# Householder step: order of the norm product and the signed beta, of two ScalarE sums, and the place of a wait

### What is the reference?

```python
def _L1_gnn_ref(features, A, W1, b1, W2, b2):
    deg = jnp.sum(A, axis=0) + jnp.sum(A, axis=1) - jnp.diagonal(A)
    d_inv_sqrt = jnp.where(deg > 0, jax.lax.rsqrt(deg), 0.0)
    L = jnp.diag(deg) - A
    L_norm = d_inv_sqrt[:, None] * L * d_inv_sqrt[None, :]
    _, U = jnp.linalg.eigh(L_norm)
    agg = jnp.einsum('mn,bnd->bmd', U.T, features)
    h = jax.nn.relu(agg @ W1 + b1)
    out = h @ W2 + b2
    return jnp.einsum('nm,bmd->bnd', U, out)
...
x = _layernorm(x + _L0_gnn_ref(x, adj, ...), axis=-1)
x = _layernorm(x + _L1_gnn_ref(x, adj, ...), axis=-1)
x = _layernorm(x + _L2_gnn_ref(x, ...), axis=-1)
x = _layernorm(x + _L3_gnn_ref(x, adj, ...), axis=-1)
```

### What does the change do?

In the step on VectorE the product with the norm (minus_bv) is issued ahead of the signed beta; it waits for the norm and for half_turned, and beta behind it for the sign test (flipped). The reciprocal comes in front of the pivot's correction. The wait for y stands in front of diff in all steps; it stood in front of the dot with y for q below 64, and in front of the reciprocal from 64 on. The dot waits for the pivot. On ScalarE the tail sum comes before the quarter sum in all steps, and one semaphore, raised by the quarter sum, stands for both.

```diff
@@ -289,20 +288,13 @@
 
             for k in range(NSTEP):
                 q = k + 1
-
-                def quarter():
-                    act.wait_ge(sumsq_done, k + 1)
-                    act.activation(sumsq[:, :], sumsq4[:, :], ACT.Copy, scale=0.25).then_inc(sumsq_set, 1)
-
                 act.wait_ge(x_ready, k + 1)
                 if q < SUMS_ON_VECTOR:
                     act.activation(junk_a[:, q:N], xrow[k % 2][:, q:N], ACT.Square, scale=2.0, accum_out=sumsq4[:, :])\
                         .then_inc(sumsq_done, 1)
-                    quarter()
-                act.activation(junk_t[:, q + 1:N], xrow[k % 2][:, q + 1:N], ACT.Square, accum_out=tail[:, :])\
-                    .then_inc(tail_done, 1)
-                if q >= SUMS_ON_VECTOR:
-                    quarter()
+                act.activation(junk_t[:, q + 1:N], xrow[k % 2][:, q + 1:N], ACT.Square, accum_out=tail[:, :])
+                act.wait_ge(sumsq_done, k + 1)
+                act.activation(sumsq[:, :], sumsq4[:, :], ACT.Copy, scale=0.25).then_inc(tail_and_sum_set, 1)
                 if k % RESCALE == RESCALE - 1:
                     act.wait_ge(w_ready, k + 1)
                     act.activation(prod[:, 1:2], prod[:, 2:3], ACT.Copy, scale=inv_gam[:, k:k + 1]).then_inc(prod_set, 1)
@@ -832,10 +824,12 @@
                     v.wait_ge(B_updated, k)
                 own(v.scalar_tensor_tensor(dxs[:, q:N], Bm[:, q:N], 1.0, x_q, ALU.mult, ALU.mult, accum_out=prod[:, 0:1]))
                 v.wait_ge(hh_own, at_g)
-                own(v.scalar_tensor_tensor(half_turned, at_most, -0.5, pivot, ALU.add, ALU.mult))
-                v.wait_ge(tail_done, k + 1)
+                at_half = own(v.scalar_tensor_tensor(half_turned, at_most, -0.5, pivot, ALU.add, ALU.mult))
+                v.wait_ge(tail_and_sum_set, k + 1)
                 at_signs = own(v.scalar_tensor_tensor(flipped, tail[:, :], NONE, at_most, ALU.is_le, ALU.not_equal))
                 v.wait_ge(norm_done, k + 1)
+                v.wait_ge(hh_own, at_half)
+                at_bv = own(v.scalar_tensor_tensor(minus_bv, norm2[:, :], half_turned, sumsq[:, :], ALU.mult, ALU.subtract))
                 v.wait_ge(hh_own, at_signs)
                 ins = v.scalar_tensor_tensor(beta, flipped, -0.5, norm2[:, :], ALU.add, ALU.mult)
                 beta_made = (beta_set, k // RESCALE + 1) if rescale else (hh_own, own_count + 1)
@@ -843,22 +837,15 @@
                     ins.then_inc(beta_set, 1)
                 else:
                     own(ins)
-                v.wait_ge(sumsq_set, k + 1)
-                at_bv = own(v.scalar_tensor_tensor(minus_bv, norm2[:, :], half_turned, sumsq[:, :], ALU.mult, ALU.subtract))
+                v.wait_ge(hh_own, at_bv)
+                own(v.reciprocal(minus_c, minus_bv))
                 v.wait_ge(*beta_made)
-                own(v.tensor_tensor(pivot, pivot, beta, ALU.subtract))
-                v.wait_ge(hh_own, at_bv)
-                if q >= Y_BEFORE_NORM:
-                    v.wait_ge(y_done, k + 1)
-                at_c = own(v.reciprocal(minus_c, minus_bv))
+                at_pivot = own(v.tensor_tensor(pivot, pivot, beta, ALU.subtract))
+                v.wait_ge(y_done, k + 1)
                 if rescale:
                     v.wait_ge(prod_set, k // RESCALE + 1)
                 at_diff = own(v.scalar_tensor_tensor(diff, BQ[:, :, q], beta, prod[:, 0:2], ALU.mult, ALU.subtract))
-                if q >= Y_BEFORE_NORM:
-                    v.wait_ge(hh_own, at_c)
-                else:
-                    v.wait_ge(y_done, k + 1)
-                    v.wait_ge(hh_own, at_c)
+                v.wait_ge(hh_own, at_pivot)
                 at_step = own(v.scalar_tensor_tensor(junk_v[:, q:N], y, minus_c, x_q, ALU.mult, ALU.mult, accum_out=step_y))
                 if k % RESCALE == RESCALE - 2:
                     own(v.reciprocal(gam_rep[:, k + 1:k + 2], inv_gam[:, k + 1:k + 2]))
```

More of the change, by code:

```diff
@@ L41 @@
 SUMS_ON_VECTOR = N // 2
-Y_BEFORE_NORM = N // 2
 E2_MIN = 1e-14
@@ L162, in build @@
         setup_done, setup_read = sem("setup_done"), sem("setup_read")
-        (x_ready, w_ready, tail_done, sumsq_done, norm_done, y_done, hh_own) = (sem(n) for n in
-            ("x_ready", "w_ready", "tail_done", "sumsq_done", "norm_done", "y_done", "hh_own"))
-        upd_ready, B_updated, sumsq_set = sem("upd_ready"), sem("B_updated"), sem("sumsq_set")
+        (x_ready, w_ready, tail_and_sum_set, sumsq_done, norm_done, y_done, hh_own) = (sem(n) for n in
+            ("x_ready", "w_ready", "tail_and_sum_set", "sumsq_done", "norm_done", "y_done", "hh_own"))
+        upd_ready, B_updated = sem("upd_ready"), sem("B_updated")
         prod_set, beta_set, gamma_set = sem("prod_set"), sem("beta_set"), sem("gamma_set")
```

### What does the profiler show before the change?

How to read it: one execution, slowest core, us unless ns; L and a number is a source line. 1 busy time by engine, 2 the same in 40 slices (tenths; PEclk the granted TensorE clock), 3 DMA queues, 4 the chain that set the end, 5 groups by cost and what they waited for, 6 DMA issues and landing times.

```text
span 501.6 us, 6494 instructions; the slowest of 8 cores (497.0 to 501.6 us)
## 1 busy us (share of the span) xinstructions
PE 240.8 (48%) x964; PEld 188.7 (38%) x964; DVE 443.4 (88%) x3219; ACT 163.1 (33%) x725; POOL 130.6 (26%) x231
## 2 busy tenths in 40 slices
PE   3345555555434444343322326028879400379983
PEld 1233333433323333232222222016868400267973
DVE  5999999999999999999999999979989999984455
ACT  1344434344444343332323225005444300004233
POOL 4222222222222222222222322105555400012301
PEclk9999999999999999999999999558789755558887
DMA  6500000000000000000000000000000000000001
GB/s 155 129 2 1 1 1 1 1 1 0 1 1 2 1 1 1 1 1 1 2 1 1 1 1 1 0 1 1 1 1 1 1 0 1 0 1 1 1 0 42
DMA packets 5149, 4.48 MB, mean 9 GB/s; under 512 B 466, under 2 KB 4084, under 8 KB 5108
## 3 DMA queue, kind: packets, MB, share of 16 engines
q1 hardware_dynamic: 5108, 4.08, 3.3%
HBM read 3.56 MB, written 0.52 MB: 8 GB/s over the span
## 4 chain that ended last, share of the span: by engine, by line
DVE 77%; PE 10%; issue 5%; POOL 5%; ACT 2%; DVEq 1%; POOLq 0%; ACTq 0%
DVE junk_v L862 6%; DVE xrow L869 6%; DVE terms L1011 5%; DVE BQ L798 5%; POOL norm L427 5%; DVE polys L1016 4%; DVE hc L853 4%; DVE BQ L802 3%; DVE hc L847 3%; DVE inv_gam L840 3%; PE bank L665 3%; DVE zt L826 3%; DVE dxs L833 3%; DVE hc L856 2%; DVE hc L837 2%
## 5 line engine op out<-in xcount | busy, mean ns | idle before, releaser
L574 PE MATMUL bank<-BQ,prod 128*128 128x127 f32 (+62 forms) x252 | 86.9, 442 | 167.0 <-DVE zt L826 167.0
L574 PEld LDWEIGHTS bank<-BQ,prod 128*128 128x128 f32 x252 | 63.1, 311 | 195.4 <-DVE zt L826 194.3
L427 POOL TENSOR_TENSOR norm<-sumsq,half_col 128x1 f32<-128x1 f32 x126 | 72.6, 576 | 219.4 <-ACT junk_a L299 120.9
L302 ACT ACTIVATE junk_t<-xrow 128x126 f32<-128x126 f32 (+62 forms) x126 | 31.2, 247 | 84.0 <-DVE xrow L869 84.0
L607 PE MATMUL bank<-hid,WihT 128*128 128x128 f32 (+3 forms) x144 | 42.8, 460 | 7.4 <-POOL hid L440 5.8
L299 ACT ACTIVATE junk_a<-xrow 128x127 f32<-128x127 f32 (+62 forms) x63 | 17.8, 283 | 83.9 <-DVE xrow L869 82.8
L334 ACT ACTIVATE gates<-bank,b_col 128x128 f32<-128x128 f32 (+3 forms) x72 | 26.4, 426 | 46.4 <-PE bank L607 29.2
L607 PEld LDWEIGHTS bank<-hid,WihT 128*128 128x128 f32 x144 | 31.7, 242 | 14.8 <-POOL hid L440 6.4
L862 DVE SCALAR_TENSOR_TENSOR junk_v<-bank,hc,xrow 128x127 f32<-128x127 f32 (+62 forms) x126 | 35.8, 284 | 0.0
L802 DVE SCALAR_TENSOR_TENSOR BQ<-xrow,upd,BQ 128x127 f32<-128x127 f32 (+62 forms) x126 | 35.4, 281 | 0.0
L869 DVE SCALAR_TENSOR_TENSOR xrow<-xrow,hc,bank 128x127 f32<-128x127 f32 (+62 forms) x126 | 35.3, 280 | 0.0
(11 more groups left out here) (377 smaller groups left out, 697.0 us busy)
## 6 DMA issues: line engine op xcount, KB each, us to landing
xs<-in_x SPq DMA_DIRECT2D x2, 256.0 KB, 3.9
out<-wnat SPq DMA_DIRECT2D x4, 128.0 KB, 2.1
W_sb<-in_L_gnn_W SPq DMA_DIRECT2D x1, 192.0 KB, 3.6
Wqkv_sb<-in_L_gnn_Wqkv SPq DMA_DIRECT2D x1, 192.0 KB, 3.8
Wg_sb<-in_L_gnn_Wg SPq DMA_DIRECT2D x2, 64.0 KB
W_sb<-in_L_gnn_W SPq DMA_DIRECT2D x2, 64.0 KB, 2.8
adj_sb<-in_adj SPq DMA_DIRECT2D x1, 64.0 KB, 2.0
Wo_sb<-in_L_gnn_Wo SPq DMA_DIRECT2D x1, 64.0 KB, 3.0
```

The costliest lines, as they stand in the source:

```text
L302: act.activation(junk_t[:, q + 1:N], xrow[k % 2][:, q + 1:N], ACT.Square, accum_out=tail[:, :])\
L427: pool.tensor_tensor(norm2[:, :], sumsq4[:, :], half_col[:, :], ALU.pow).then_inc(norm_done, 1)
L574: pe.matmul(bank_y[k % 2][:, q:N], prod[:, z:z + 1].broadcast_to([N, N]), BQ[:, 0, q:N], start=True, stop=True)\
```

### What were the times without the change?

| | before |
|---|---|
| device time, median of 3 | 502.0 us (499.94 to 503.5) |
| profiled execution | 503.41 us |
| its span, slowest core (of 497.0 to 501.6) | 501.6 us |
| Householder steps, in that span | about 10 to 300 us |
| VectorE busy | 443.4 us (88%) |
| TensorE matmul busy | 240.8 us (48%) |
| ScalarE busy | 163.1 us (33%) |
| GpSimd busy | 130.6 us (26%) |
| chain that ended last | VectorE 77%, TensorE 10%, issue 5%, GpSimd 5%, ScalarE 2% |

### What was predicted before the run?

The prediction took VectorE to bound the 126 Householder steps, through small column operations waiting for each other's results. Gains of 7.5 us (wide steps) and 3 us (narrow) gave 502 - 10.5 = 491.5 us, range 487 to 498.

### Did it help?

New time over old: 0.976, so faster.

| | before | after |
|---|---|---|
| device time, median | 502.0 us (499.94 to 503.5) | 491.0 us (487.89 to 491.17) |
| ratio after / before | | 0.976 (95% interval 0.9733 to 0.9788) |
| profiled execution | 503.41 us | 487.89 us |
| its span, slowest core | 501.6 us | 486.2 us |
| first to last new row x, 126 steps | 288.13 us | 275.86 us |

The account below looks back on a forecast made before the run.

Parts of the forecast that it names:

- VectorE bounds the steps through results that wait for each other, and never waits long for another engine: In the 126 Householder steps VectorE is the bound; its small column operations stand behind each other's results.
- minus_bv would start right behind the norm, and from there to the dot 0.53 to 0.55 us: Wide step, row of 91: minus_bv starts at about 102.35 to 102.40, norm landing at 102.31; dot near 102.92.
- 0.12 us for each wide step (q below 64), 7.5 us: Gain in the 63 steps with q below 64, as minus_bv no longer stands behind the sign test: 7.5 us.
- 0.05 us for each narrow step, 3 us, since the norm itself ended the wait there: 63 narrow steps: 0.02 to 0.08 us each, more in the wider, where y held the reciprocal; taken as 0.05.
- The joint signal would be there in time: Wide step: tail sum a little earlier, quarter sum behind it, ScalarE's one signal for both up by about 102.15.
- y would bind little on diff: Wide step: the product for y ends at 102.68, just ahead of diff near 102.78, so its wait costs little.
- The way to a slower kernel, y seen 0.35 us late: Diff behind late y: dot near 103.13, 0.07 later; 63 such steps give 506 us; slower by over 1%: 0.03.
- Nothing behind the steps changes: The part of the kernel after the 126 Householder steps was to keep its time.
- The sum, 10.5 us: Whole kernel: 7.5 us from wide steps and 3 us from narrow ones, 502 - 10.5 = 491.5 us.

### Why was the prediction right?

The main cause: beta, with its wait for the sign test, no longer stands between GpSimd's norm and minus_bv. Before, beta started 0.26 us after the sign test and minus_bv 0.08 behind it, 0.34 in all, which was 0.17 (q from 64 on) to 0.22 us (q below 64) after the norm's end. After, minus_bv starts 0.05 to 0.06 us after that end, and beta is made while minus_bv is on its way to the reciprocal. From half_turned to the dot with y a step with q below 64 went from 0.99 to 0.85 us, the others from 0.90 to 0.85, which is 11.8 of the 12.3 us that the 126 steps lost (288.1 to 275.9). With only minus_bv and beta put back in the old order the kernel took 501.6 us, ratio to before 0.9998, and the steps 11.2 us more than after. Most of that price was beta's own place in front of minus_bv (0.08 to 0.09 us a step), less of it the wait for the sign test's result (0.03 to 0.04).

In the 63 narrow steps (q from 64 on) the order alone would not have paid. Before, y held the reciprocal there: in 52 of them it started 0.105 to 0.108 us after the modelled end of y's product. These steps took 134.4 us before and 130.9 after; 138.1 with y's wait put back at its old places, and 136.2 with beta put back in front of minus_bv. Only both moves together made them shorter.

Point by point:

- **VectorE bounds the steps through results that wait for each other, and never waits long for another engine.** Right in the main. Its instruction count stayed at 3219 and its busy time fell by only 7.7 us, while the kernel's median fell by 11.0. But y held it in most narrow steps before, and GpSimd's norm holds it now: in 82 of the 126 steps minus_bv starts within 0.045 us of the norm's end.
- **minus_bv would start right behind the norm, and from there to the dot 0.53 to 0.55 us.** Right: 0.05 to 0.06 us behind it, then 0.255 + 0.296 = 0.55 in the wide steps and 0.259 + 0.287 = 0.55 in the narrow ones. In part that is luck: the 0.55 had been read from beta to the dot. From minus_bv to the dot the narrow steps took 0.280 + 0.210 = 0.49 before, and the new order made it longer, as pivot and diff now stand behind the reciprocal.
- **0.12 us for each wide step (q below 64), 7.5 us.** Too small: 0.14 a step, 8.7 us. It took one figure for two stretches. In the first 30 steps the sign test hardly waited for the tail sum and a step gained 0.11; in the next 32 it waited some 0.08 us, and a step gained 0.17. The forecast for the step with a row of 91 was itself 0.14 (the dot at 102.92 instead of 103.06), and no reason was given for going below it.
- **0.05 us for each narrow step, 3 us, since the norm itself ended the wait there.** The size was right (0.056, 3.5 us), the reason only in part. The norm ended the wait of beta, which started 0.09 us behind its end on average (0.166 less the 0.076 between beta and minus_bv), but the reciprocal behind it waited for y. The prediction named that hold for the wider of these steps alone; it was there in at least 52 of the 63. The reorder took 0.11 us from the way to minus_bv, the moved wait for y 0.02 from minus_bv to the reciprocal, and 0.08 was given back between reciprocal and dot. That this came to the forecast size was luck.
- **The joint signal would be there in time.** Right: the sign test follows half_turned by 0.075 us in wide and narrow steps, its pitch where nothing is waited for. ScalarE's part alone, on the kernel before, gave 3.6 us of steps; with the new order in place it is worth 1.4, as a late tail now hides behind the norm. So the parts do not add.
- **y would bind little on diff.** Right. In 24 of the first 32 steps diff starts 0.037 to 0.039 us after the modelled end of y's product, held by at most 0.02 us. The place of y's wait decides whether the reorder pays. With the wait put back in front of the reciprocal (narrow steps) and the dot (wide ones), the kernel took 497.9 us, ratio 0.9956. In narrow steps the reciprocal then stood 0.379 us behind minus_bv instead of 0.259, held by y.
- **The way to a slower kernel, y seen 0.35 us late.** It did not come: where y was waited for, VectorE went on 0.04 us (diff) to 0.11 us (the reciprocal) after the modelled end of its product.
- **Nothing behind the steps changes.** VectorE was busy there for 163.4 us before and after. The rest of the profiled execution took 201.2 us before and 198.2 after, at a granted TensorE clock of 0.72 and 0.77 on average. The 2.9 us go with that core's clock and not with the change: core 2 had 0.77 both times and took 196.7 and 196.6 us, and within the execution before, the two cores at 0.72 to 0.73 took 201.0 and 201.2 us, the six at 0.76 to 0.78 196.6 to 197.8.
- **The sum, 10.5 us.** The steps gave 12.3. The lowest of the five times fell by 12.05 us (499.94 to 487.89), the medians by only 11.0, so that 491.5 came within 0.5 us of the measured median is in part luck.

The Trainium skill, page "VectorE: DVE Perf Modes", section "Rules for kernel authors", advises for chained operations to keep their number down rather than the semaphores. No run here changed their number, so the first half isn't tested: with 3219 instructions on VectorE in both kernels, their order and the places of the waits were worth 11 us. On the second half the measurement differs: with y's wait on the dot as well, the dot stood 0.344 us behind the reciprocal instead of 0.296.

### What carries over to other kernels?

In a chain of small column operations, count from the result that arrives last (here the norm) to the next long operation, and keep off that stretch all that doesn't need it: issue its first reader at once, and use the time until that result can be read for the operations that others wait for. When an operation moves forward, move the waits of its neighbours too, each to the last place that still holds it safe and shadowed: the same reorder was worth 11 us with y's wait on diff, and 2 us with it at its old places, where it even made the 63 narrow steps 3.7 us longer. Repeat the reading for each stretch of a loop whose sizes change.

### What did the runs show of the hardware?

- A small VectorE operation that needs nothing new started 0.07 to 0.08 us after a neighbour with a span of 0.15 us, and 0.13 to 0.14 us after minus_bv and diff, with spans of 0.21 to 0.22. One that needs a result of VectorE started 0.03 to 0.05 us after the end of that operation's span (minus_bv, 0.21 to 0.22 long, to the reciprocal 0.25), and beta, which waits for the norm too, 0.10 us after the end of the sign test's (0.26 from start to start).
- A second wait on an operation cost about 0.05 us even when it had long been met: the dot stood 0.344 us behind the reciprocal with two waits and 0.296 with one. The chain of before has a piece "DVEq L839", 0.02 us, with 0.03 and 0.04 of issue about it. The Trainium skill, page "Perfetto Trace Analysis", section "Identifying Dependency Chains", says that an instruction that waits for several engines may get separate semaphore instructions ahead of it; the trace agrees.
- A reciprocal that y held started 0.105 to 0.108 us after the modelled end of y's product, in 52 of 63 narrow steps before; diff, held by y, 0.037 to 0.039 us after it in 24 of the first 32 steps after. Why the two differ isn't shown.
- GpSimd's root of one column took 0.55 to 0.59 us in the steps shown (0.57 in the median of all 126, 0.67 at most), longer than any VectorE operation on rows there. In 82 of the 126 steps it, and the square ahead of it, now set when minus_bv can start.
